# Walsh-Hadamard butterflies in recursive order, drained inside the up-projection loop

**Profile.** One profiled execution on the slowest core, in us unless ns is written; L12 is line 12 of the kernel. 1 busy time (PEld: TensorE's weight loads), 2 busy tenths in 40 slices (PEclk: granted clock), 3 DMA queues, 4 the chain that ended last, 5 costly groups with the idle time before them and its releaser, 6 DMA issues.

```text
span 3347.3 us, 33492 instructions; the slowest of 8 cores (3283.0 to 3347.3 us)
## 1 busy us (share of the span) xinstructions
PE 2532.5 (76%) x12352; PEld 1218.0 (36%) x12352; DVE 817.0 (24%) x1268; ACT 592.5 (18%) x732; POOL 318.1 (10%) x253
## 2 busy tenths in 40 slices
PE   1298797897887975715999999999903288867885
PEld 1153453543534522312444444444400033323332
DVE  3312414324224140031010012222288700000001
ACT  5313223223133130140000000000003210000000
POOL 0000000000000001101111111111100011111110
PEclk9999898998998987857999999999955588988997
DMA  5412303303205029927887888888500099999997
GB/s 161 106 19 27 38 1 38 38 1 39 32 8 64 1 29 154 128 66 63 76 76 76 76 76 77 77 78 78 56 0 0 8 132 110 110 126 149 118 115 139
DMA packets 652043, 231.62 MB, mean 69 GB/s; under 512 B 595312, under 2 KB 644464, under 8 KB 645744
## 3 DMA queue, kind: packets, MB, share of 16 engines
q0 software_dynamic: 643088, 176.70, 56.4%
q1 hardware_dynamic: 8800, 52.78, 4.6%
HBM read 389.37 MB, written 16.78 MB: 121 GB/s over the span
## 4 chain that ended last, share of the span: by engine, by line
PE 61%; DMA 17%; DVE 15%; issue 4%; ACT 3%; DVEq 1%; SPq 0%; ACTq 0%; POOLq 0%; POOL 0%
PE pfd L750 13%; PE pfd L743 13%; DMA arena<-w2t 10%; PE pfd L412 7%; PE pfd L361 7%; PE pfd L858 6%; PE pfd L388 3%; DVE arena L534 3%; DVE arena L707 3%; DVE arena L712 3%; PE pfd L458 3%; PE pfd L450 3%; PE pfd L476 2%; PE pfd L591 2%; ACT arena L486 2%
## 5 line engine op out<-in xcount | busy, mean ns | idle before, releaser
L743 PE MATMUL pfd<-arena 128*128 128x512 bf16 x2048 | 777.4, 380 | 17.2 <-DMA arena<-w1t 17.2
L750 PE MATMUL pfd<-arena 128*128 128x512 bf16 x2048 | 777.2, 379 | 7.9 <-DMA arena<-w3t 7.9
L858 PE MATMUL pfd<-arena 128*128 128x512 bf16 x2048 | 481.3, 399 | 98.2 <-DMA arena<-w2t 97.9
L858 PEld LDWEIGHTS pfd<-arena 128*128 128x128 bf16 x2048 | 206.2, 102 | 373.2 <-issue 159.2
L743 PEld LDWEIGHTS pfd<-arena 128*128 128x128 bf16 x2048 | 200.6, 98 | 259.5 <-issue 18.5
L750 PEld LDWEIGHTS pfd<-arena 128*128 128x128 bf16 x2048 | 200.6, 98 | 250.5 <-issue 9.5
L450 PE MATMUL pfd<-arena 128*128 128x512 bf16 x448 | 187.1, 418 | 122.1 <-DVE arena L534 112.3
L767 DVE TENSOR_TENSOR arena<-arena,pfd 128x512 bf16<-128x512 bf16 x128 | 88.0, 687 | 748.6 <-ACT arena L759 748.6
L486 ACT ACTIVATE arena<-pfd 128x1024 bf16<-128x1024 f32 x192 | 196.7, 1024 | 401.6 <-PE pfd L476 395.1
L361 PE MATMUL pfd<-arena 128*128 128x512 bf16 x1024 | 223.7, 381 | 25.9 <-DMA arena<-wk 25.9
L412 PE MATMUL pfd<-arena 128*128 128x256 bf16 x2048 | 224.9, 273 | 0.0
(11 more groups left out here) (56 smaller groups left out, 1687.5 us busy)
## 6 DMA issues: line engine op xcount, KB each, us to landing
arena<-w2t POOLq DMA_DIRECT2D x64, 1024.0 KB, 26.6
arena<-w1t POOLq DMA_DIRECT2D x64, 512.0 KB, 7.4
arena<-w3t POOLq DMA_DIRECT2D x64, 512.0 KB, 9.5
arena<-x SPq DMA_DIRECT2D x24, 1024.0 KB, 5.9
arena<-wo POOLq DMA_DIRECT2D x32, 512.0 KB, 12.9
arena<-wq POOLq DMA_DIRECT2D x8, 1024.0 KB, 14.3
arena<-wk POOLq DMA_DIRECT2D x8, 1024.0 KB, 21.8
arena<-wv POOLq DMA_DIRECT2D x8, 1024.0 KB, 26.1
```

The lines of the kernel that those rows point to most:

```text
L743: lambda e, _b=gate_b, _dc=dc, _qb=qb, _buf=wbuf: e.matmul(pf(_b)[:, :], w1_sv[_buf][:, _dc * 128:(_dc + 1) * 128], xln2T3[:, _dc, _qb * 5 ...
L750: lambda e, _b=lin_b, _dc=dc, _qb=qb, _buf=wbuf: e.matmul(pf(_b)[:, :], w3_sv[_buf][:, _dc * 128:(_dc + 1) * 128], xln2T3[:, _dc, _qb * 51 ...
L858: lambda e, _b=bank, _hb=hb, _buf=hbuf, _s=slot, _qb=qb: e.matmul(pf(_b)[:, :], colh[_buf][:, (_hb % 32) * 128:((_hb % 32) + 1) * 128], hs ...
```

**Starting point.**

| what | value |
|---|---|
| time, lowest and highest of two runs | 3343.94 and 3671.61 us (median 3507.78) |
| the profiled execution: its time, and its span (slowest core) | 3349.36 and 3347.3 us |
| spans of the eight cores | 3283.0 to 3347.3 us |
| TensorE matmuls busy | 2532.5 us, 76% |
| VectorE busy | 817.0 us, 24% |
| ScalarE busy | 592.5 us, 18% |
| matmuls of lines 743 and 750 (up-projection) | 1554.6 us |
| matmuls of line 858 (down-projection), and their wait for w2t | 481.3 and 97.9 us |
| the chain that ended last: PE, DMA, VectorE | 61%, 17%, 15% |

**Reference program.**

```python
x = x + attn(layernorm(x), w_q, b_q, w_k, b_k, w_v, b_v, w_o, b_o)   # 16 heads of 128
h = layernorm(x)
hidden = silu(einsum('bsd,hd->bsh', h, W1)) * einsum('bsd,hd->bsh', h, W3)  # d 2048, h 8192
hidden = fwht(hidden)              # 13 butterfly stages (a+b, a-b), / sqrt(8192)
out = x + einsum('bsh,dh->bsd', hidden, W2)
```

**Modification.** The pairs of the two halves of 32 blocks come from a recursive list (all of a quarter, then all of the next, then the pairs between them) in place of stage after stage. Both lists are drained in the loop, up to 6 pairs per block together; a pair of the lower half can go once its partner has had the distance-32 pair, a pair of the upper half likewise. The rest follows behind the loop, lower half first. The 128x128 transform takes the blocks in the order of their slots' last VectorE writes, and the down-projection's waits name the latest copy of its half.

```diff
-        def bfly_pairs(lo, hi, dists):
-            out = []
-            for dd in dists:
-                for i0 in range(lo, hi, 2 * dd):
-                    for i in range(i0, i0 + dd):
-                        out.append((i, dd))
-            return out
+        def bfly_rec(base, size):
+            if size == 2:
+                return [(base, 1)]
+            h = size // 2
+            return (bfly_rec(base, h) + bfly_rec(base + h, h) +
+                    [(i, h) for i in range(base, base + h)])
...
-        bf_pending = []
+        bf_lower = bfly_rec(0, 32)
+        bf_upper = bfly_rec(32, 32)
...
-            if hb == 31:
-                bf_pending = bfly_pairs(0, 32, [1, 2, 4, 8, 16])
             if hb >= 32:
                 emit_one_bfly(hb - 32, 32)
-                drained = 0
-                while (bf_pending and drained < 8 and
-                       bf_pending[0][0] + bf_pending[0][1] <= hb - 32):
-                    emit_one_bfly(*bf_pending.pop(0))
-                    drained += 1
-        while bf_pending:
-            emit_one_bfly(*bf_pending.pop(0))
-        for i, dd in bfly_pairs(32, 64, [1, 2, 4, 8, 16]):
-            emit_one_bfly(i, dd)
+            drained = 0
+            while drained < 6:
+                if bf_lower and bf_lower[0][0] + bf_lower[0][1] + 32 <= hb:
+                    emit_one_bfly(*bf_lower.pop(0)); drained += 1; continue
+                if bf_upper and bf_upper[0][0] + bf_upper[0][1] <= hb:
+                    emit_one_bfly(*bf_upper.pop(0)); drained += 1; continue
+                break
+        for lst in (bf_lower, bf_upper):
+            while lst:
+                emit_one_bfly(*lst.pop(0))
...
+        h128_order = sorted(range(NHB), key=lambda i: slot_last_v.get(loc[i], 0))
...
-        for i in range(NHB):
+        for pos, i in enumerate(h128_order):
...
-                bank = 2 * (i % 2) + half
+                bank = 2 * (pos % 2) + half
...
-                                                       ("S", S_h128_chunk[31])]
+                                                       ("S", max(S_h128_chunk[i]
+                                                                 for i in range(32)))]
...
-                             ("S", S_h128_chunk[63])]
+                             ("S", max(S_h128_chunk[i] for i in range(NHB)))]
```

More of the change, by code:

```diff
@@ L805, in build_nc @@
             for half in range(2):
-                bank = 2 * (i % 2) + half
+                bank = 2 * (pos % 2) + half
                 T_h1 = emit("tensor",
-                            lambda e, _i=i, _s=slot, _h=half: e.matmul(
-                                PF[_i % 2][:, _h * 512:(_h + 1) * 512], h128_s[:, :],
+                            lambda e, _p=pos, _s=slot, _h=half: e.matmul(
+                                PF[_p % 2][:, _h * 512:(_h + 1) * 512], h128_s[:, :],
                                 hslot(_s, _h * 512, (_h + 1) * 512),
@@ L816, in build_nc @@
             S_h128 = emit("scalar",
-                          lambda e, _i=i, _s=slot: e.activation(
-                              out=hslot(_s, 0, TQ), in_=PF[_i % 2][:, :],
+                          lambda e, _p=pos, _s=slot: e.activation(
+                              out=hslot(_s, 0, TQ), in_=PF[_p % 2][:, :],
                               func=AF.Identity, scale=FW_SCALE),
@@ L821, in build_nc @@
             for half in range(2):
-                g_set(f"pbank{2 * (i % 2) + half}", "S", S_h128)
+                g_set(f"pbank{2 * (pos % 2) + half}", "S", S_h128)
             S_h128_chunk[i] = S_h128
```

**After the run.** Change in run time: -3.9%.

The changed kernel is faster: the ratio of its time to that of the kernel before is 0.9606, 95% interval 0.955 to 0.9662. The median of its 11 runs is 3223.96 us (3180.01 to 3540.56), against 3343.26 us (3305.06 to 3671.61) in 10 runs of the kernel before.

A forecast was written before the change was run, and what follows sets the result against it. VectorE alone was taken to set the pace between the projections, and w2t transfers the down-projection behind it. Moving 83 pairs into the loop gave 3344 - 133 = 3211 us, between 3185 and 3255.

The forecast's parts named there:

- The count of pairs and their price: Behind the up-projection loop: 63 of 146 pairs stay, 1.60 us each, 101 us; 83 pairs or 133 us less.
- The loop has room: Up-projection loop: TensorE busy all 820 us, VectorE 144; seven pairs need 11 us of VectorE, so TensorE should not wait.
- The strongest counter-argument: Loop: seven pairs hold up TensorE 11 us in about 20 blocks, 220 us back, near 3430 us; slower given 0.02.
- a block was taken to last about 24 us: Up-projection loop: a block takes about 24 us, of which seven pairs need 11 of VectorE.
- The end of the 128x128 transform: Behind the last pair: transform ends some 15 us later, against 20 before; not added, since the transfers bind.
- A step that was wrong: Down-projection: it waits for transfers, 29.45 us at 2697.13, so its end hangs on the first w2t issue, 133 us earlier.
- the sum: Whole kernel: 3344 - 133 = 3211 us.

**Why the prediction was right.**

The main cause: 83 of the 146 butterfly pairs (a pair is an addition and a subtraction of two whole blocks) that VectorE worked through alone behind the up-projection loop went into the loop, where its idle time hid them. The stretch from the loop's last product to the first transfer of w2t, the weights of the down-projection, shrank from 235.6 to 102.4 us on every core, and the mean span over the cores fell by the same amount, from 3305.3 to 3172.5 us.

- **The count of pairs and their price.** It was forecast that 63 pairs stay behind the loop and take 101 us, 133 us less. The trace shows 63 pairs in 100.9 us, 1.60 us each, and a gain of 133.2 us on all eight cores. Pairs on VectorE form one chain, each operation waiting for the one before, and so counting by the emission conditions was enough.
- **The recursive order is what makes pairs ready.** With both halves drained in the loop but the lists left stage after stage, the tail shrank by 24.2 us only, to 211.4 us, and the ratio was 0.9963 (0.9922 to 1.0003). A list by stages gives, until the last block comes, only 15 of its 16 pairs of distance 1. By the same count the recursive one gives 49 of each half's 80 pairs up to the second last block.
- **The loop has room, but far less than the forecast took it to have.** The strongest counter-argument was that seven pairs, 11 us, ahead of a block's product would hold up TensorE in about 20 blocks. It was set aside because a block was taken to last about 24 us. That reading was wrong. A block lasts 13.8 us in the trace; 24 us is presumably the summed busy time of the loop's two groups of matmuls, 1554.6 us, over 64 blocks, though their records overlap. By the conditions 13 blocks carry seven pairs, and there seven pairs and two products leave VectorE idle for 1.2 of 13.8 us. TensorE did not wait all the same: it was busy for all 820 us between 1600 and 2420 us in both kernels, VectorE's busy time rose from 143.7 to 260.4 us, and the loop took 875.7 us before and after. The product that came 5 us late did no harm, since by the code its bank is needed again only two blocks on. So the conclusion held with a margin that was luck: an eighth pair would have asked for 14.3 us in a block of 13.8 (an estimate from 1.59 us a pair and 0.8 us a product; no run has it). Nor did the weight transfers that GpSimd issues in the loop cost more to issue: 1143 ns a w1 issue against 1142, 1152 ns a w3 issue against 1150. The Trainium skill (GPSIMD Engine Reference, 1. Specifications) says that GpSimd shares its SBUF interfaces with VectorE and contends with VectorE instructions that have two SBUF inputs, which these pairs are. The issue times of this case show nothing of it.
- **The end of the 128x128 transform does not come on top.** It was forecast some 15 us behind the last pair in place of 20, and without effect, since the transfers bind; the median of the cores is 14.6 us against 21.0. Two runs show no effect clear of their intervals: with the new order of the transform alone the kernel took 1.0011 (0.9971 to 1.0051) of the time before, and with the pairs moved but the transform in its old order 0.9579 (0.9533 to 0.9625). The 6 us came back as waits for the first w2t transfers: with the pairs moved, the copy of the first output tile starts 35.0 us behind the last pair with the new order and 34.9 us with the old.
- **A step that was wrong, without harm to the sum.** The forecast had the kernel's end hang on the issue of the first w2t transfers, because the chain of the kernel before waits 29.45 us for one at 2697.13 us. That transfer was not one of the first four. It filled the buffer that the down-projection's first 32 matmuls had just freed, and these had started at 2688.35 us, with the end of the transform and, as on all eight cores, without a wait for w2t. With the transfers released at the loop's end, 101 us sooner, the down-projection was 21.7 us ahead at its fourth output tile, but the mean span fell by 6 us only, to 3166.2 us in two runs. By the code four of the 64 transfers find a free buffer before the transform ends, so most of the 101 us could not be used; why not even the lead at the fourth tile was kept stays open. The last pair releases both the transfers and the last blocks of the transform. The change moved the last pair itself and so both.
- **The time.** 3211 us was forecast. The ratio of 0.9606, taken of the 3344 us that the forecast started from, is 3212 us. That it came so close is in part luck: the single runs behind the ratio spread from 3180 to 3224 us. In the trace the loop and the tail take the same time on every core and the down-projection 636 to 690 us, which no term of the sum covered.

**What to carry to other kernels.**

A stretch in which one engine works alone while the others wait is priced by its operations times their start-to-start distance; work moved from there into a stretch where that engine idles was gained in full here, since every product that it delayed had buffers to spare. Read the room from the distance between two turns of the loop (13.8 us here), not from summed busy times of instructions that overlap (24 us here). What limited the move was the order of the list and not the cap: by the count, any cap from four pairs a block up drains the same 98 pairs before the last block with the recursive order, and the same 30 with the stage order, which holds nearly all of them back to the end. The Trainium skill (Perfetto Trace Analysis, Optimization Strategy, the one under Identifying Performance Opportunities) advises interleaving regimes with different bounds; here it was worth 3.9%. And where one event releases two chains, moving the event moves both; releasing one of them 101 us earlier brought 6 us of mean span, in two runs.

**What was not expected of the hardware.**

**Neighbouring cores slow down together in the down-projection.** In the profiled execution of the changed kernel, the stretch from the first w2t issue to the end took 666.9, 679.3, 689.9 and 688.5 us on cores 0, 1, 4 and 5, and 636.3 to 644.2 us on the other four. With w2t released early it was the pair 0 and 1:

```profile
core 0: 3213.0 us, clock 0.905
core 1: 3221.0 us, clock 0.902
core 2: 3143.4 us, clock 0.916
core 3: 3157.4 us, clock 0.907
core 4: 3134.4 us, clock 0.912
core 5: 3160.3 us, clock 0.910
```

The clock hardly differs, but the time of a w2t transfer from issue to landing does: a median of 28.3 and 27.4 us on cores 0 and 1, and 23.2 to 25.4 us on the other six. In the changed kernel it was 26.6 to 27.3 us on the four slow cores and 23.9 to 25.1 us on the rest. In the kernel before, cores 6 and 7 took 660.9 and 678.2 us where the other six took 641.1 to 651.6. The Trainium skill (HBM Reference, Specifications (TRN2)) says that two cores share a memory domain and its bandwidth. That the slow cores come in neighbouring pairs agrees with it if neighbours share a domain; no run here shows that, nor that bandwidth was the limit, nor why it is one pair and not another. The slow pair sets the slowest core, and 30 us of it are about 1% of the time.

**The fourth transfer of a burst waits.** GpSimd issues three w2t transfers in 5.0 us, and the fourth only after 9.6 us (5.9 to 12.8 us on the eight cores), though its buffer is free and the profile names no wait. On the slowest cores of the other five runs it took 7.5 to 9.9 us. The reason is not shown. In the timeline of the changed kernel the first three start at 2532.04 us, and then comes:

```profile
2546.68 1.69 POOL L840 DMA_DIRECT2D arena<-w2t  x1 [9.62 <-issue]
```

**The transform's matmuls ran at either level of the clock.** Busy time by stretch, at the end of the transform, of the kernel before and then of the changed one (columns as above):

```profile
2668.00:2688.00 20.00, 16.46 (x34) 3.31 (x32) 0.32 (x1) 16.55 (x17) 6.71 (x4) 0.50 1.14 102
```

```profile
2530.00:2548.00 18.00, 8.59 (x28) 2.82 (x29) 1.16 (x2) 13.12 (x13) 6.34 (x4) 0.90 1.07 96
```

Before, the granted clock was 0.50, the 1.2 GHz level, behind 234 us in which TensorE was busy for 47 us; this core of the changed kernel got 0.90, mostly the 2.4 GHz level, and two matmuls took 0.59 us in place of 1.03. That the change is the reason is not shown: the last 16 matmuls of the transform took 0.61 us each on five cores before and on four after, and 0.38 us on the rest. On this core it changed nothing in the end, since the first w2t transfer had not landed.
